# The first row tiles of the expert loop and the last attention pair in one order; row indices by a one-tensor operation

### What is the reference?

```python
x: (2, 1024, 256) float32            # N = 2048 tokens
xn = layernorm(x)
out = x + attention(xn) + ffn(xn)
# attention: 16 heads, 4 for keys and values; keys and values of positions 0..895 are
# averaged in 14 blocks of 64, the last 128 keep their own; softmax over 14 + 128 keys
# ffn: 16 experts, 4 per token by the router; weights w are the normalised top scores
g, u = xn @ gate_proj[e], xn @ up_proj[e]       # 256 -> 224 each
out[token] += w * ((silu(g) * u) @ down_proj[e])
```

### What does the change do?

The loading of the loop's first eight row tiles no longer stands behind the store of the last pair's sums: that store is issued after the eight loads. TensorE turns row tiles 0 and 1, then turns the last pair's probabilities (into banks 6 and 7), makes tile 0's gate and up products, and then multiplies the last pair's probabilities with the values. ScalarE makes the high parts of expert 12, keeps the turned probabilities, makes those of expert 13, and does experts 14 and 15 at the ends of the next two steps. VectorE adds the last pair's residual after the low part of tile 1. The row index of a tile, `max(xg[:, D], trash[:, t])`, is made by `tensor_scalar` with the trash column as its scalar operand in place of `tensor_tensor`.

```diff
--- before.py
+++ after.py
@@ -347,7 +347,8 @@
         L_Q, L_QS, VLOC_BANK = (7, 0), (1, 2), 6
         V_BANKS = (0, 4)
         FOLDED = 4
-        SPLITS = ((), (4, 5), (6, 7), (8, 9), (), (), (10, 11), (12, 13, 14, 15))
+        SPLITS = ((), (4, 5), (6, 7), (8, 9), (), (), (10, 11))
+        LAST_SPLITS = (12, 13, 14, 15)
         L_BANKS = (1, 2, 3, 5)
 
         L_TURNED = ((1, 2), (3, 6))
@@ -373,7 +374,11 @@
 
         def attended_bank(u, t):
 
-            return bank[u + 4 if t.counts is None and t.off == REMOTE - 1 else u]
+            return bank[u + 4 if t.last else u]
+
+        def turned_bank(u, t):
+
+            return bank[u + 6 if t.last else u]
 
         class Counts(dict):
 
@@ -407,6 +412,10 @@
             @property
             def first(self):
                 return self.counts is None and self.off == 0
+
+            @property
+            def last(self):
+                return self.counts is None and self.off == REMOTE - 1
 
             def more(self, k):
 
@@ -552,9 +561,11 @@
                         sp.wait_ge(xs_in[q], K * GT * DMA)
                     for n in range(3, (E - EARLY) // 2):
                         load_pair(n)
-                store_sum(i)
+                if i < REMOTE - 1:
+                    store_sum(i)
                 if i + 2 < REMOTE:
                     load_residual(i + 2)
+
             def load_task(j, s):
                 tile = sp.value_load(td_i[0:1, ds(j, 1)], min_val=0, max_val=N * K // P - 1)
                 sp.dma_start(xg[s][:, :], xs_d[ds(tile * P, P), :]).then_inc(xg_in[s], DMA)
@@ -564,6 +575,7 @@
                 sp.wait_ge(c_s[u], REMOTE)
             for j in range(RING):
                 load_task(j, j)
+            store_sum(REMOTE - 1)
 
             def load_next(j, r, count):
                 sp.wait_ge(idx_ready, count(r + 1))
@@ -768,8 +780,8 @@
 
             def p_keep(u, t):
                 act.wait_ge(c_pt[u], t.count(1))
-                nc.scalar.copy(prT[u][0:HALF, 0, :], bank[u][0:HALF, D:D + P])
-                nc.scalar.copy(prT[u][:, 1, :], bank[u][0:HALF + 1, D + P:2 * D]).then_inc(c_pT[u], 1)
+                nc.scalar.copy(prT[u][0:HALF, 0, :], turned_bank(u, t)[0:HALF, D:D + P])
+                nc.scalar.copy(prT[u][:, 1, :], turned_bank(u, t)[0:HALF + 1, D + P:2 * D]).then_inc(c_pT[u], 1)
 
             def attention_act(t):
                 for u in range(NB):
@@ -791,9 +803,10 @@
             pairs(attention_act)
 
             nc.scalar.activation(sg[0][:, 0:1], ident[:, 0:1], ACT.Silu)
-            for u in range(NB):
-                p_keep(u, Pair(0, REMOTE - 1))
-
+
+            def split_late(k):
+                act.wait_ge(w_late[(k - EARLY) // 2], 6 * DMA)
+                split_high(k)
 
             def step(j):
                 t = j + 2
@@ -801,10 +814,10 @@
                     act.wait_ge(x_turned, t.done)
                     nc.scalar.copy(xh[t.par][:, :, :], bank[t.par][:, 0:D].rearrange("p (c n) -> p c n", c=DC)).then_inc(xh_ready, 1)
                 if j.counts is None and j.r == -1:
-
-                    for k in SPLITS[REMOTE]:
-                        act.wait_ge(w_late[(k - EARLY) // 2], 6 * DMA)
-                        split_high(k)
+                    split_late(LAST_SPLITS[0])
+                    for u in range(NB):
+                        p_keep(u, Pair(0, REMOTE - 1))
+                    split_late(LAST_SPLITS[1])
                 t = j + 1
                 if t.exists:
                     act.wait_ge(gu_done, t.done)
@@ -822,6 +835,8 @@
                     if not t.first_there():
                         act.wait_ge(scattered[t.place], t.scattered())
                     nc.scalar.copy(ysb[t.place][:, :], bank[6 + t.par][:, 0:D]).then_inc(y_ready, 1)
+                if j.counts is None and 0 <= j.r < 2:
+                    split_late(LAST_SPLITS[2 + j.r])
 
             steps(act, step, (NS - 3) // ROUND)
 
@@ -1202,9 +1217,6 @@
                 l_attended(u)
                 rope(u, Pair(0, 0))
             pairs(attention)
-            for u in range(NB):
-                attended(u, Pair(0, REMOTE - 1))
-
 
             def step(j):
                 t = j + 2
@@ -1212,6 +1224,9 @@
                     dve.wait_ge(xh_ready, t.done)
                     nc.vector.tensor_tensor(xl[t.par][:, :, :], bank[t.par][:, 0:D].rearrange("p (c n) -> p c n", c=DC),
                                             xh[t.par][:, :, :].bitcast(F32), ALU.subtract).then_inc(xl_ready, 1)
+                if j.counts is None and j.r == -1:
+                    for u in range(NB):
+                        attended(u, Pair(0, REMOTE - 1))
                 t = j + 1
                 if t.exists:
                     dve.wait_ge(sg_ready, t.done)
@@ -1219,7 +1234,7 @@
                                                    ALU.mult, ALU.mult).then_inc(av_ready, 1)
                     if t.counts is not None or t.r >= RING:
                         dve.wait_ge(scattered[t.place], t.scattered(RING))
-                    nc.vector.tensor_tensor(idx[t.slot][:, :], xg[t.slot][:, D:D + 1], trash[:, ds(t.number, 1)], ALU.max).then_inc(idx_ready, 1)
+                    nc.vector.tensor_scalar(idx[t.slot][:, :], xg[t.slot][:, D:D + 1], trash[:, ds(t.number, 1)], None, ALU.max).then_inc(idx_ready, 1)
                 t = j
                 if t.exists:
                     dve.wait_ge(ah_ready, t.done)
@@ -1511,8 +1526,8 @@
 
             def p_turn(u, t):
                 pe.wait_ge(c_p[u], t.count(1))
-                nc.tensor.transpose(bank[u][0:HALF, D:D + P], pr[u][:, 0:HALF], ident)
-                nc.tensor.transpose(bank[u][0:HALF + 1, D + P:2 * D], pr[u][:, HALF:HK + 1], ident).then_inc(c_pt[u], 1)
+                nc.tensor.transpose(turned_bank(u, t)[0:HALF, D:D + P], pr[u][:, 0:HALF], ident)
+                nc.tensor.transpose(turned_bank(u, t)[0:HALF + 1, D + P:2 * D], pr[u][:, HALF:HK + 1], ident).then_inc(c_pt[u], 1)
 
             def attend(u, t):
                 pe.wait_ge(c_pT[u], t.count(1))
@@ -1544,9 +1559,7 @@
             pe.wait_ge(bdg_ready, 1)
             pairs(attention_pe)
             for u in range(NB):
-                p_turn(u, Pair(0, REMOTE - 1))
-            for u in range(NB):
-                attend(u, Pair(0, REMOTE - 1))
+                pe.wait_ge(c_out[u], REMOTE)
 
 
             def three(o, hi, lo, w_hi_, w_lo_, e, width):
@@ -1592,6 +1605,9 @@
                     for c in range(DC):
                         last = nc.tensor.transpose(bank[t.par][:, c * P:(c + 1) * P], xg[t.slot][:, c * P:(c + 1) * P], ident)
                     last.then_inc(x_turned, 1)
+                if j.counts is None and j.r == -1:
+                    for u in range(NB):
+                        p_turn(u, Pair(0, REMOTE - 1))
                 t = j + 1
                 if t.exists:
                     e = expert(t)
@@ -1601,6 +1617,9 @@
                         pe.wait_ge(w_lo, E)
                     pe.wait_ge(xl_ready, t.done)
                     three(bank[2 + t.par][:, 0:2 * I], xh[t.par], xl[t.par], wgu_h, wgu_l, e, 2 * I).then_inc(gu_done, 1)
+                if j.counts is None and j.r == -1:
+                    for u in range(NB):
+                        attend(u, Pair(0, REMOTE - 1))
                 t = j
                 if t.counts is None and t.r == 0:
                     for u in range(NB):
```

### What did one profiled run look like?

One profiled execution on the slowest core, in us unless ns is written; L12 is line 12 of the kernel. 1 busy time (PEld: TensorE's weight loads), 2 busy tenths in 40 slices (PEclk: granted clock), 3 DMA queues, 4 the chain that ended last, 5 costly groups with the idle time before them and its releaser, 6 DMA issues.

```text
span 427.7 us, 8599 instructions
## 1 busy us (share of the span) xinstructions
PE 368.4 (86%) x2259; PEld 309.5 (72%) x2260; DVE 256.4 (60%) x816; ACT 185.9 (43%) x537; POOL 242.9 (57%) x211
## 2 busy tenths in 40 slices
PE   0599996889989997995469999999999999998970
PEld 0483475678856775674259999999999999988860
DVE  4888235799347999999156555555555555544430
ACT  1541246455312652136165555555555555445430
POOL 3501556565653568936088665765655755546573
PEclk9999998989999999699569999999999999999995
DMA  7990212221249640179324766766864766647443
GB/s 252 364 296 28 75 67 84 76 75 68 70 134 314 188 151 24 49 212 250 115 70 80 118 102 112 114 107 102 127 104 88 124 106 107 104 80 118 49 53 46
DMA packets 49016, 51.36 MB, mean 120 GB/s; under 512 B 5473, under 2 KB 46049, under 8 KB 48993
## 3 DMA queue, kind: packets, MB, share of 16 engines
q0 software_dynamic: 14640, 19.34, 27.1%
q1 hardware_dynamic: 34352, 31.74, 26.3%
HBM read 29.63 MB, written 21.43 MB: 119 GB/s over the span
## 4 chain that ended last, share of the span: by engine, by line
PE 62%; DVE 12%; DMA 9%; issue 7%; ACT 5%; POOLq 2%; POOL 1%; SPq 1%; another core or an unknown queue 0%; DVEq 0%; ACTq 0%
PE bank L1234 52%; DMA out_rows<-y,idx 7%; PE bank L1593 3%; PE bank L1611 3%; DMA x_all<-in_L_attn_x 1%; POOL out_rows L640 1%; DVE l L1054 1%; POOLq L633 1%; PE bank L1358 1%; DVE lmax L1057 1%; DVE pr L1180 1%; ACT x_all L662 1%; PE bank L1246 1%; ACT wgu_hi L713 1%; ACT lex L730 1%
## 5 line engine op out<-in xcount | busy, mean ns | idle before, releaser
L640 POOL DMA_INDIRECT out_rows<-y,idx x79 | 122.0, 1545 | 73.6 <-ACT y L824 34.2
L618 POOL DMA_INDIRECT xn_by_expert<-x_all,slot_i x64 | 66.1, 1033 | 20.4 <-issue 15.7
L1234 PE MATMUL bank<-wgu_hi,xh 128*128 x158 | 65.7, 416 | 6.2 <-DVE xl L1213 3.8
L1218 DVE SCALAR_TENSOR_TENSOR act<-bank,xg,sg 128x224 f32<-128x224 f32 x79 | 35.5, 450 | 55.9 <-ACT sg L811 52.4
L1213 DVE TENSOR_TENSOR xl<-bank,xh 128x256 fp32r<-128x256 f32 x79 | 33.5, 424 | 44.4 <-ACT xh L802 37.6
L1234 PE MATMUL bank<-wgu_lo,xh 128*128 x158 | 59.1, 374 | 0.0
L1234 PE MATMUL bank<-wgu_hi,xl 128*128 x158 | 58.7, 372 | 0.0
L811 ACT ACTIVATE sg<-bank 128x224 f32<-128x224 f32 x79 | 28.3, 358 | 57.8 <-PE bank L1234 52.9
L1234 PE MATMUL bank<-wdn_hi,ah 112*128 x158 | 51.6, 326 | 1.0 <-DVE al L1226 0.6
L824 ACT COPY y<-bank 128x256 f32<-128x256 f32 x79 | 29.5, 374 | 39.9 <-PE bank L1234 18.0
L1234 PE MATMUL bank<-wdn_hi,al 112*128 x158 | 44.7, 283 | 0.0
(11 more groups left out here) (218 smaller groups left out, 768.9 us busy)
## 6 DMA issues: line engine op xcount, KB each, us to landing
xg<-xn_by_expert SPq DMA_DIRECT2D x79, 129.0 KB
wgu<-in_L_ffn_gate_proj SPq DMA_DIRECT2D x16, 224.0 KB, 6.4
wgu<-in_L_ffn_up_proj SPq DMA_DIRECT2D x16, 224.0 KB, 6.6
wdn<-in_L_ffn_down_proj SPq DMA_DIRECT2D x16, 224.0 KB, 7.1
x_all<-in_L_attn_x SPq DMA_DIRECT2D x8, 256.0 KB, 4.8
xr<-in_L_attn_x SPq DMA_DIRECT2D x16, 128.0 KB, 4.9
out_rows<-xr SPq DMA_DIRECT2D x16, 128.0 KB
out_rows<-y,idx POOLq DMA_INDIRECT x79
```

The source lines that it names most:

```text
L618: gp.indirect_dma_start(xs_d, bass.IndirectOffsetOnAxis(slot_i[:, z, r:r + 1], 0), x_all[:, z, :], None).then_inc(xs_in[q], DMA)
L640: gp.indirect_dma_start(out_rows, bass.IndirectOffsetOnAxis(idx[r % RING][:, 0:1], 0), ysb[r % 4][:, :], None, compute_op=ALU.add).then_in ...
L1218: nc.vector.scalar_tensor_tensor(av[t.par][:, :], bank[2 + t.par][:, I:2 * I], xg[t.slot][:, D + 1:D + 2], sg[t.par][:, :], ALU.mult, ALU. ...
L1234: return nc.tensor.matmul(o, lhsT, rhs, start=start, stop=stop)
```

### How long did it take before?

| what | value |
|---|---|
| median of 3 runs | 428.13 us (427.97 to 430.02) |
| profiled execution, its own time | 429.53 us |
| its span | 427.7 us |
| PE busy | 368.4 us (86%) |
| VectorE busy | 256.4 us (60%) |
| ScalarE busy | 185.9 us (43%) |
| GpSimd busy | 242.9 us (57%) |
| time of the chain that ended last | PE 62%, VectorE 12%, DMA 9%, issue 7%, ScalarE 5% |

### What happened to the run time?

Change in run time: -0.48%.

| | before | after |
|---|---|---|
| median, 20 runs each | 428.88 us (426.36 to 430.91) | 426.94 us (423.21 to 429.25) |
| ratio of the times | | 0.9952, 95% interval 0.9929 to 0.9976 |
| profiled execution, its own time | 429.53 us | 428.39 us |
| its span | 427.7 us | 426.6 us |

The account below looks back on a forecast made before the run. It took TensorE to bound the kernel from about 226 us, and latency to bound the loop's start. Gains of 2.7 + 1.5 - 0.4 = 3.8 us, less 1.8, left 2.0 us: 426.0 us, range 424.2 to 428.2.

Parts of the forecast that it names:

- the earlier loads: Before the loop: SyncE no longer waits for the last pair's sums or issues their stores first; rows land some 2.7 us earlier.
- The clock behind it: Tile 0 to tile 3: without the idle hole TensorE's clock rises for good once; counted within the 9.5 us estimate.
- From tile 0 to tile 3: Start of tile 0's gate and up products to tile 3's: 9.5 us instead of 11.0, value products included at 2.6.
- Turning the probabilities: At the loop's start, turning the last pair's probabilities adds 0.4 us on the path.
- The waits of ScalarE: Loop's first steps: late store wait about 1 us, high parts of experts 14 and 15 delay copies; 1.8 us off altogether.
- GpSimd's slack: In the loop: GpSimd's first scatter moves back by some 2 us, which its slack takes up.
- the forecast 3.8: Gain at the loop's start before deductions: 2.7 us earlier rows plus 1.5 tile stretch minus 0.4 turning.
- the prediction's rival: First four tiles: ScalarE waits keep TensorE's clock low, products cost 3.62 us, end 430.6 us; slower by over 0.5%: 0.09.

### Why was the prediction right, and which steps of it were not?

The prediction was 426.0 us, a gain of 2.0 us; measured were 426.94 against 428.88 us, a gain of 1.9 us (ratio 0.9952, 0.9929 to 0.9976). The time lay in the range of 424.2 to 428.2 us and on the forecast side; with 0.48% the gain was just within the 0.5% that had been given 0.42, and not beyond it, which had been given 0.49. Several terms of the sum missed, and that the total came out is luck: they missed both ways.

Below, a place in time is counted from one mark in each profile, the reciprocals of the last attention pair on VectorE, and the fourth tile is the fourth that ScalarE copies out. Runs "with constant waits" have GpSimd's waits for earlier scatters written as constants and its scatters written out; the kernel before in that form took 0.9993 of its time (0.9966 to 1.0021).

- **The main cause: two parts of about equal worth.** With constant waits and in the same rounds, the new row index alone gave a ratio of 0.9922 (0.9894 to 0.9949), the new order alone 0.9926 (0.9892 to 0.9959), both together 0.9897 (0.9850 to 0.9945). At the fourth tile the profiles are ahead of the kernel before in the same form by 2.0 us with the index alone, by 1.6 us with the order alone, and by 3.8 and 2.8 us in two profiles with both. What the order gives comes from the earlier loads; it would be more if the products moved behind them did not take some 2 us back.
- **The row index on VectorE.** The old form reads two tensors of SBUF, the on-chip memory. Three of them, at the loop's start, took 2.26, 1.51 and 1.82 us instead of 0.15, each while GpSimd was making low parts, and each ended within 0.05 us of the end of a GpSimd instruction; TensorE then stood 1.85 us before tile 2. The new form, with one tensor and the trash column as a value per partition, took 0.20 us under the same low parts. Alone it brought 426.54 against 429.32 us, and a lead over the kernel before of 3.1 us at the fourth tile that was still 3.0 us at the last scatter. The Trainium skill, on the page "SBUF — State Buffer", section "Who interferes with whom", says that a VectorE instruction with two SBUF inputs contends with a GpSimd instruction that reads SBUF, and that one with at most one such input, outside the two-port modes, does not. By that rule the 2.26 us are a wait and not work, and the traces agree: 0.20 us under the low parts with the new form, 0.15 us for the old form where GpSimd makes none.
- **The clock behind it.** The prediction counted on no second fall of TensorE's clock, and after the change it stayed at 1.00 in 222 to 226 us, where it was 0.60 before. But this is no certain gain: a run of the kernel before with constant waits kept 1.00 there too, with TensorE idle 1.02 us before tile 2 instead of 1.85, and its time was the same (0.9993). Its profile was 1.0 us ahead at the fourth tile, nearly all of it gained behind the start of tile 2's products, where also the third row index took only 0.29 us. Of the 3.1 us of the index alone some 1.0 us may thus be this difference, and 2.0 us are the index.
- **The earlier loads.** Predicted were 2.7 us. The first row tile came 3.7 us earlier (11.41 to 7.73 us). 2.9 us of this are what the new order took out: from SyncE's load of the last pair's residual to its first load of a row tile it was 5.83 us before and 2.91 after. That is the predicted term, and near it. The other 0.9 us were not foreseen. SyncE may load that residual only when the store of the pair two earlier has landed; it did so 3.58 us behind the mark before and 2.70 after. In the three profiles with the old order this didn't matter (2.48 to 3.82 us): the row loads waited for the last pair's products and started at 9.41 to 9.43 us in all three. With the new order that landing sets the start, and it varies: in six profiles SyncE loaded the residual at 1.96 to 5.81 us, and the first row tile was turned 5.0 to 5.4 us later, at 7.35 to 10.83 us.
- **From tile 0 to tile 3.** Predicted were 9.5 us from the start of tile 0's gate and up products to that of tile 3's, with the last pair's products inside, instead of 11.0, a gain of 1.5. Measured were 10.63 us (212.17 to 222.80), a gain of 0.4. This is the term that failed most. The products took 3.51 us and not 2.6, with the clock still at 0.52 in 214 to 218 us, and TensorE idled 0.45 us before tile 3. With the index alone and the products ahead of the loop, where they ran while TensorE waited for rows, the same stretch took 7.96 us. Over the runs the way from the first rows to the fourth tile took 19.3 and 19.4 us with the one-tensor index and the products ahead of the loop, and 21.3 to 22.2 us with them inside, 21.3 also with the high parts ahead of the loop. So the move gives back some 2 to 3 us of the 3.7 that the loads bring. With the row index and the earlier loads alone the kernel took 424.47 us (ratio 0.9889), no worse than the 424.65 us (0.9916) with everything in the same rounds.
- **Turning the probabilities.** Predicted 0.4 us on the path; from the first rows to tile 0's gate products it took 4.33 us against 4.23, so 0.1.
- **The waits of ScalarE.** Predicted 1.8 us off, 1 us for the late store and the rest for two high parts. ScalarE stood idle 0.16 us where it waits for the store, and TensorE lost 0.45 us before tile 3. With all four high parts ahead of the loop the kernel was no faster (425.39 against 425.49 us).
- **GpSimd's slack.** The prediction let the first scatter slip 2 us and called it free. It didn't slip (28.98 us behind the mark before, 28.87 after). The slack is there: with constant waits two profiles of the changed kernel had their first scatter at 27.9 and 28.9 us and kept their leads of 4.9 and 3.8 us over the kernel before to the end (4.8 and 4.1), and a first scatter at 25.1 us gained nothing. Still the profiled execution of the changed kernel lost 2.3 of its 3.9 us in the loop, when a scatter that had to see all earlier ones landed started 6.9 us after its predecessor (4.6 before, 5.3 and 5.4 in those two profiles), and output copies waited 29.0 us for landed scatters against 17.2. Whether the loss was chance or belongs to the looped scatters stays open.

So the 3.9 us gained at the loop's start agree with the forecast 3.8 as a sum only: an early landing of a store made up for the slow products. And the deduction of 1.8 us was near the 2 us that were then missing in the times, but the profile shows its loss in the loop and not, as forecast, at ScalarE at the loop's start. The kernel did not end slower, at 430.6 us, as the prediction's rival had it with a low clock over four tiles: the clock was at its high level from about 218 us, behind 4 us in which TensorE was busy throughout.

### What carries over to other kernels?

Before moving work, look for small vector operations whose time is ten times its usual: here one operand fewer in a 128x1 operation brought what a rearrangement of five engines' programs brought. Work that stood in an engine's idle time is not free to move behind the thing it waited for; count it at the clock that the engine will have there. A load that is moved forward in an engine's program is then set by the wait that stands before it, so look at that wait in more than one profile. And where a kernel's executions scatter by 1%, compare profiles from a mark near the change and stage by stage, with the unchanged kernel profiled twice: here its two profiles, in nearly the same program, lay 1 us apart.

### What was not expected of the hardware?

- TensorE's clock, at the same place in nearly the same program (only GpSimd's waits, its loop and TensorE's first waits for low parts were written otherwise), was 0.60 over 4 us in one execution and 1.00 in another; ahead of it TensorE had idled 1.85 us and 1.02 us.
- With scatters issued 1.85 us apart the wait at the next expert's first scatter was 5.32 us in one execution and 3.82 us in another, with the previous scatter started 6.9 and 5.4 us before.
